# One wait for each gather of a group, on steps of VectorE, in a graph layer's edge loop

## The chip, the cores and the metric

The kernel runs on one core of a Trainium2 chip. The metric is the time of one execution on the device, in microseconds. The chip's engines run at the same time, each through its own list of instructions in order, and meet at semaphores: an instruction waits until a semaphore has reached a number, and another engine's instruction, or a finished DMA, counts it up.

## The reference

One layer of a graph network with 12500 nodes of 64 features and 400000 edges that are sorted by their target `dst`:

```python
m_in = concatenate([x[src], x[dst], edge_attr], axis=-1)      # 64 + 64 + 16 per edge
h = silu(m_in @ W1 + b1)
messages = silu(h @ W2 + b2)
agg = segment_sum(messages, dst, num_segments=12500)
x_new = silu(concatenate([x, agg], axis=-1) @ W3 + b3)
out = layernorm(x + x_new)
```

## The kernel before

The edges are cut into 390 groups of 1024 (8 tiles of 128) and one shorter last group. A group's edges have targets in a window of 48 neighbouring nodes. For each tile the kernel builds `edge_in`, 128 edges by 128 columns: 48 columns say by a one which target of the window the edge has, 64 hold the source node's features, 16 the edge's own. One matrix product with a table per window (`w_in`) then does the first layer. `edge_in` has 12 places (`S = 12`), so that a group's place is written again 12 groups later.

The source features of seven of the eight tiles are fetched by GpSimd: one indirect DMA a tile (a gather of 128 rows of 64 floats), line 519. Those of the eighth tile (`PICKED`) are picked on chip: TensorE multiplies all nodes' features by one-hot rows (line 1117, 13 pieces of two matmuls), and VectorE selects from the results in two rounds (`pick`, lines 876 and 880, which count `s_picked`, and 882). The picks of a group lie in two rounds spread over the steps; a step has two of them as a rule.

The loop is written out, one `step(g)` after the other, on each engine:
- TensorE: first layer of group g + 1 (lines 1072, 1073), transposes of g + 2 (line 1055, counted by `s_in_T`), the pieces of the pick, a wait for VectorE's `pair` of g, second layer of g + 1 (line 1078, `s_z2`), sums of the messages of g (line 1100).
- ScalarE: first silu of g + 1 (614), copy of the transposed inputs of g + 2 (610), the edge features of g + 4 (605), second silu of g + 1 (618).
- VectorE: bias of the second layer of g + 1 (line 811, `s_biased`), adding the sums of g (842), the one-hot columns of g + 4 (797, `s_oh`; `LEAD` is 4), then on the messages of g + 1 a sum (822, `s_every`), a mask (827, `s_masked`), a second sum (831) and the pair (834, `s_pair`), then one-hot rows for the pick (864) and the two picks.
- SyncE loads indices and edge features in chunks of 8 groups and a window's table each step.
- GpSimd gathers the first 12 groups at once, 93 gathers, and then, for each group v, waits until group v - 12 has been transposed, and gathers it (`refill`). For the first group of a chunk `fill` also waits for the chunk's indices.

TensorE's transposes of a group wait for all its gathers to have landed (`rows_landed`). Ahead of the loop, the nodes' terms are computed; behind each 24 steps a lot of finished nodes is normalised and stored.

Of the kernel before, what the change touches and what calls it, by code (L numbers as in the profile page):

```python
# [23 lines left out]
def gnn_layer(nc, x, src, dst, edge_attr, W1, b1, W2, b2, W3, b3, out):  # L24
# [9 lines left out]
    FULL = E // G  # L34
# [7 lines left out]
    OH, XS, EA = slice(0, WIN), slice(WIN, WIN + H), slice(WIN + H, P)  # L42
# [11 lines left out]
    S = 12  # L54
# [3 lines left out]
    LEAD = 4  # L58
# [26 lines left out]
    ROUNDS = 2  # L85
# [16 lines left out]
    def ended(n, r):  # L102

        return n * NP + max(j for j, (of, _) in enumerate(PIECES) if of == r)
# [20 lines left out]
    READ_IN = {}  # L125
# [9 lines left out]
    def tiles_of(g):  # L135
        return TT if g == FULL else T - picked(g)
# [8 lines left out]
    with ctx:  # L145
        def sb(name, shape, dt=F32):
            return ctx.enter_context(nc.sbuf_tensor(name, shape, dt))
# [4 lines left out]
        def sem(name):  # L152
            return ctx.enter_context(nc.semaphore(name))
# [6 lines left out]
        edge_in = sb("edge_in", [P, S, T, P])  # L160
        src_i = sb("src_i", [P, RING, CH, T], I32)
# [97 lines left out]
        s_src = [sem(f"src_loaded{q}") for q in range(RING)]  # L259
# [6 lines left out]
        s_xg = [sem(f"x_gathered{s}") for s in range(S)]  # L266
        s_eac = sem("ea_placed")
        s_rel = sem("dst_rel_made")
        s_oh = sem("onehot_made")
        s_in_T = sem("edge_in_transposed")  # L270
# [4 lines left out]
        s_biased = sem("z2_biased")  # L275
        s_msg = sem("messages_done")
        s_cut = sem("tail_cut")
        s_every = sem("tiles_summed")
        s_masked = sem("messages_masked")
        s_other = sem("second_node_summed")  # L280
        s_pair = sem("pair_made")
# [10 lines left out]
        s_picked = sem("rows_picked")  # L292
# [63 lines left out]
        def done(k, v):  # L356

            return k * B + (v + 1)

        def ring(v):  # L360

            return v // CH % RING, v % CH

        def loaded(k, v):
            return k * 16 + 16 * (v // B + 1)
# [134 lines left out]
        @block.gpsimd  # L500
        def _(pool):
            nc.gpsimd.memset(ident[:], 0.0).then_inc(s_ident, 1)
            pool.wait_ge(s_ident, 1)
            nc.gpsimd.affine_select(out=ident[:], in_=ident[:], compare_op=ALU.not_equal, fill=1.0, base=0,
                                    pattern=[[-1, P]], channel_multiplier=1).then_inc(s_ident, 1)
            nc.gpsimd.iota(iota[:], pattern=[[1, P]], base=0, channel_multiplier=0,
                           allow_small_or_imprecise_dtypes=True).then_inc(s_const, 1)


            nc.gpsimd.iota(early[:], pattern=[[P * PER_GROUP, Q]], base=-PER_GROUP * SETTLED, channel_multiplier=PER_GROUP,  # L510
                           allow_small_or_imprecise_dtypes=True).then_inc(s_const, 1)
            nc.gpsimd.iota(key_of[:], pattern=[[P, SETS]], base=0, channel_multiplier=1,
                           allow_small_or_imprecise_dtypes=True).then_inc(s_const, 1)
            nc.gpsimd.iota(place_of[:], pattern=[[P, PLACES]], base=0, channel_multiplier=0,
                           allow_small_or_imprecise_dtypes=True).then_inc(s_const, 1)

            def gather(indices, to_slot, tiles, arrived):
                for t in range(tiles):
                    pool.indirect_dma_start(  # L519
                        out=edge_in[:, to_slot, t, XS], out_offset=None, in_=x[:, :],  # L520
                        in_offset=bass.IndirectOffsetOnAxis(ap=indices[:, t:t + 1], axis=0),
                    ).then_inc(arrived, 16)

            def fill(k, v, tiles):
                q, column_of = ring(v)
                if column_of == 0:
                    pool.wait_ge(s_src[q], loaded(k, v))
                    pool.nop(nofuse=True)
                gather(src_i[:, q, column_of, :], v % S, tiles, s_xg[v % S])

            for g in range(S):
                fill(0, g, tiles_of(g))
            pool.wait_ge(s_flag, 1)
            general = pool.value_load(flags_i[0:1, 0:1], min_val=0, max_val=1)
            with pool.If(general == 0):
                def refill(k, v, tiles):

                    pool.wait_ge(s_in_T, done(k, v - S))
                    pool.nop(nofuse=True)
                    fill(k, v, tiles)  # L540

                for g in range(S, FULL):
                    refill(0, g, tiles_of(g))
                pool.wait_ge(s_in_T, FULL - S + 1)
                pool.wait_ge(s_tail, 16)
                gather(src_i[:, ring(FULL)[0], FULL % CH, :], FULL % S, TT, s_xg[FULL % S])
            with pool.Else():
                def gather_both(tiles):
                    gather(src_i[:, 0, 0, :], SRC, tiles, a_gath[SRC])
                    gather(dst_i[:, 0, 0, :], DST, tiles, a_gath[DST])  # L550

                with pool.Fori(0, FULL) as g:
                    pool.wait_ge(a_load, g * 48 + 48)
                    pool.nop(nofuse=True)
                    gather_both(T)
                pool.wait_ge(a_load, FULL * 48 + 48)
                gather_both(TT)
# [667 lines left out]
```

## Time and profile before

| | us |
|---|---|
| median of 3 runs | 4450.21 (4441.81 to 4459.27) |
| profiled execution | 4448.45 |
| its span, first to last instruction | 4446.6 |
| TensorE busy (matmuls) | 3728.8 (84%) |
| VectorE busy | 2767.7 (62%) |
| GpSimd busy | 2632.0 (59%) |
| ScalarE busy | 1055.3 (24%) |
| mean granted clock of TensorE | 0.899 of full speed |

How to read it: an engine's busy time is the union of its instructions' times. A matmul's end is modelled. What is idle before an instruction is put down to what ended it: an engine's instruction, "issue" where the profile shows nothing that was waited for, and "remote" where the semaphore came long after the instruction that counts it up had ended. GpSimd's instruction of a gather lasts as long as the making of its descriptors; the transfer follows.

### The profile page before, as it was taken

The page shows a single profiled execution, that of the slowest core. Times are in us where ns is not written, and L with a number is a line of the kernel's source. Part 1 is how long each engine was busy: PE and PEld are TensorE (multiplying, and loading weights), DVE is VectorE, ACT ScalarE, POOL GpSimd, SP SyncE. Part 2 cuts the span into 40 slices and gives each one's busy share as a digit, 9 for nine tenths or more (in the row PEclk, how much of TensorE's full clock was granted, in tenths as well). Part 3 has the DMA queues.
Part 4 walks back from the last instruction along what each step waited for, and adds up shares of the span by engine and source line. Part 5 has one row for each costly group of instructions (what it writes and reads, how often), then busy time and mean ns, then how long its engine had stood idle before and what let it go on. Part 6 is the DMA issues. An engine that isn't in the chain of part 4 may idle for free. (4 is left out here: it accounts for less than half of the span.)

```text
span 4446.6 us, 55765 instructions
## 1 busy us (share of the span) xinstructions
PE 3728.8 (84%) x19180; PEld 2764.2 (62%) x19180; DVE 2767.7 (62%) x4834; ACT 1055.3 (24%) x1714; POOL 2632.0 (59%) x2785
## 2 busy tenths in 40 slices
PE   1588888888888888888888889888888888888887
PEld 1366666666666666666666666666666666666665
DVE  2366666666666666666666666666666666666667
ACT  0222222222222222222222222222222222222223
POOL 7366656566666656666666666666666566666650
PEclk6698899999999899898999889899999999889888
DMA  4211111111111111111111111111111111111110
GB/s 99 61 28 34 32 28 34 33 34 28 34 34 28 34 33 30 32 28 39 28 33 28 34 34 29 34 34 34 28 28 39 28 35 34 30 32 28 38 23 10
DMA packets 323693, 149.52 MB, mean 34 GB/s; under 512 B 213054, under 2 KB 278623, under 8 KB 323414
## 3 DMA queue, kind: packets, MB, share of 16 engines
q0 software_dynamic: 88800, 91.11, 10.8%
q1 hardware_dynamic: 232774, 54.48, 5.7%
q8 instruction: 159, 2.61, 0.3%
q14 instruction: 120, 0.98, 0.1%
q10 hardware_dynamic: 1840, 0.34, 0.1%
HBM read 136.09 MB, written 9.62 MB: 33 GB/s over the span
## 5 line engine op out<-in xcount | busy, mean ns | idle before, releaser
L519 POOL DMA_INDIRECT edge_in<-in_x_dram,src_i x2775 | 2630.8, 948 | 1698.6 <-issue 912.9
L1117 PE MATMUL pick_ps<-parts,rows_T 128*128 128x512 f32 (+1 forms) x9100 | 2374.6, 414 | 275.9 <-issue 134.1
L1117 PEld LDWEIGHTS pick_ps<-parts,rows_T 128*128 128x128 f32 x9100 | 1760.6, 203 | 753.0 <-issue 229.5
L811 DVE TENSOR_TENSOR z_ps<-z_ps,b_rep 128x512 f32<-128x512 f32 x391 | 273.1, 698 | 1051.8 <-remote 714.6
L618 ACT ACTIVATE z_ps<-z_ps,zero_col 128x512 f32<-128x512 f32 x391 | 258.9, 662 | 2644.8 <-DVE z_ps L811 2065.2
L1055 PEld LDWEIGHTS in_ps<-ident,edge_in 128*128 128x128 f32 x3128 | 357.4, 146 | 590.2 <-issue 578.0
L1055 PE MATMUL in_ps<-ident,edge_in 128*128 128x128 f32 x3128 | 504.1, 292 | 208.9 <-issue 201.1
L1078 PEld LDWEIGHTS z_ps<-w_bd,h_T 128*128 128x128 f32 x3128 | 427.2, 200 | 70.6 <-DVE pair L834 35.4
L610 ACT COPY in_T<-in_ps 128x1024 f32<-128x1024 f32 x391 | 395.6, 1012 | 282.7 <-remote 242.0
L1078 PE MATMUL z_ps<-w_bd,h_T 128*128 128x128 f32 x3128 | 435.3, 284 | 30.8 <-DVE pair L834 28.4
L1073 PE MATMUL z_ps<-in_T,w_in 128*64 128x512 f32 x782 | 426.6, 621 | 31.8 <-issue 30.8
L1072 PE MATMUL z_ps<-in_T,w_in 128*64 128x512 f32 x782 | 419.3, 615 | 24.7 <-issue 20.9
L864 DVE TENSOR_TENSOR rows_T<-agg_ps,key_of 128x896 fp32r<-128x896 f32 x350 | 379.1, 1083 | 0.0
L882 DVE TENSOR_REDUCE edge_in<-kept 128x64 f32<-128x512 f32 x350 | 370.3, 1058 | 12.1
L880 DVE COPY_PREDICATED kept<-hot_place,pick_ps 128x512 f32<-128x512 int32 x350 | 255.0, 729 | 138.7 <-remote 100.1
L614 ACT ACTIVATE h_T<-z_ps,b_col 128x512 f32<-128x512 f32 x391 | 267.7, 685 | 310.1 <-remote 278.0
L827 DVE TENSOR_TENSOR z_ps<-z_ps,beyond 128x512 f32<-128x512 f32 x391 | 273.6, 700 | 13.4
L831 DVE TENSOR_REDUCE pair<-z_ps 128x64 f32<-128x512 f32 x391 | 270.3, 691 | 13.4
L822 DVE TENSOR_REDUCE every<-z_ps 128x64 f32<-128x512 f32 x391 | 268.4, 686 | 9.7 <-issue 3.4
L876 DVE TENSOR_TENSOR kept<-pick_ps,hot_place 128x512 f32<-128x512 f32 x350 | 240.1, 686 | 49.3 <-remote 29.3
L842 DVE TENSOR_TENSOR sums<-sums,agg_ps 128x48 f32 x391 | 79.9, 204 | 242.5 <-remote 198.6
L797 DVE TENSOR_TENSOR edge_in<-agg_ps,dst_rel 128x384 f32<-128x384 f32 x391 | 215.1, 551 | 0.4 <-issue 0.4
(104 smaller groups left out, 1200.9 us busy)
## 6 DMA issues: line engine op xcount, KB each, us to landing
edge_in<-in_x_dram,src_i POOLq DMA_INDIRECT x2775
ea<-in_edge_attr_dram SPq DMA_DIRECT2D x48, 512.0 KB
w_in<-node_terms SPq DMA_DIRECT2D x391, 12.0 KB
node_terms<-h_T SPq DMA_DIRECT2D x12, 256.0 KB
node_terms<-lot_T SPq DMA_DIRECT2D x12, 256.0 KB
y<-in_x_dram SPq DMA_DIRECT2D x15, 192.0 KB
term<-node_terms SPq DMA_DIRECT2D x15, 192.0 KB
out_dram<-y SPq DMA_DIRECT2D x15, 192.0 KB
```

Of the source, the lines that this page charges most:

```text
L519: pool.indirect_dma_start(out=edge_in[:, to_slot, t, XS], out_offset=None, in_=x[:, :], in_offset=bass.IndirectOffsetOnAxis(ap=indices[:, ...
L610: nc.scalar.copy(in_T[:, :, :], in_ps[:, :, :]).then_inc(s_in_c, 1)
L811: nc.vector.tensor_add(z2, z2, b2_rep[:, :].unsqueeze(1).to_broadcast([P, T, H])).then_inc(s_biased, 1)
L827: nc.vector.tensor_mul(messages, messages, beyond[:, v // CH % 2, v % CH, :].rearrange("p (a c) -> p c a", a=2).unsqueeze(3).to_broadcast( ...
L831: nc.vector.tensor_reduce(pair[:, v % 2, 1, :], z2_ps[:, :].rearrange("p (k f) -> p f k", f=H), AX.X, ALU.add).then_inc(s_other, 1)
L864: nc.vector.tensor_tensor(rows_T[:, n % ROW_SETS, :, :], agg_ps[:, KEYS].unsqueeze(1).to_broadcast([P, SETS, P]), key_of[:, :].unsqueeze(2 ...
L882: nc.vector.tensor_reduce(edge_in[:, TARGET[n] % S, PICKED, XS], kept[:, :, :].rearrange("p k f -> p f k"), AX.X, ALU.add).then_inc(s_row, 1)
L1055: last = nc.tensor.transpose(in_ps[:, t // HT, t % HT * P:(t % HT + 1) * P], edge_in[:, s, t, :], ident[:, :])
L1072: nc.tensor.matmul(z1_ps[0:H, :], w_in[:, v % NW, :], in_T[:, 0, :], start=True, stop=True)
L1073: nc.tensor.matmul(z1_ps[H:P, :], w_in[:, v % NW, :], in_T[:, 1, :], start=True, stop=True).then_inc(s_z1, 1)
L1078: last = nc.tensor.matmul(z2_ps[:, c * P:(c + 1) * P], h_T[:, c * P:(c + 1) * P], w2_bd[:, :], start=True, stop=True)
L1117: last = nc.tensor.matmul(pick_ps[at % PICK_BANKS][:, 0:(b - a) * H], rows_T[:, n % ROW_SETS, c, :], parts[:, j, a:b, :].rearrange("p k f ...
```

## The change

In the loop, group v is gathered in the shadow of step g = v - 7 of VectorE. Each of its gathers waits for one step of VectorE: the bias, the one-hot columns, the sum, the mask and the pair of step g, and then the picks that VectorE reads in step g. A gather beyond that list waits for the last entry again. The wait for TensorE's transposes, made 12 groups back, is gone. The gathers stand in the loop's own code now (line 553 of the changed kernel) and no longer in `fill`. Groups 0 to 11 and the other branch are as they were.

```diff
+                BEHIND = 7
+                assert LEAD < BEHIND < S - 2
+
                 def refill(k, v, tiles):
 
-                    pool.wait_ge(s_in_T, done(k, v - S))
-                    pool.nop(nofuse=True)
-                    fill(k, v, tiles)
+                    g = v - BEHIND
+                    by_step = [(s_biased, done(0, g + 1)), (s_oh, done(0, g + LEAD)), (s_every, done(0, g + 1)),
+                               (s_masked, done(0, g + 1)), (s_pair, done(0, g + 1))]
+                    reads = [n * ROUNDS + r + 1 for n, r in READ_IN.get(g, ())]
+                    by_step += [(s_picked, at) for at in reads]
+                    q, column_of = ring(v)
+                    if column_of == 0:
+                        pool.wait_ge(s_src[q], loaded(k, v))
+                    for t in range(tiles):
+                        made, count = by_step[min(t, len(by_step) - 1)]
+                        pool.wait_ge(made, count)
+                        pool.nop(nofuse=True)
+                        pool.indirect_dma_start(
+                            out=edge_in[:, v % S, t, XS], out_offset=None, in_=x[:, :],
+                            in_offset=bass.IndirectOffsetOnAxis(ap=src_i[:, q, column_of, t:t + 1], axis=0),
+                        ).then_inc(s_xg[v % S], 16)
 
                 for g in range(S, FULL):
                     refill(0, g, tiles_of(g))
-                pool.wait_ge(s_in_T, FULL - S + 1)
+                pool.wait_ge(s_pair, done(0, FULL - BEHIND + 1))
```

On GpSimd, where the loop begins (group 12), the order of before is this; `edge_in_transposed` is `s_in_T`:

```order
L534 TENSOR_LOAD flags_i [waits general_known]
L534 ISA x2
L535 COMPARE_AND_BRANCH
L519 DMA edge_in<-in_x_dram,src_i 128x64 [waits edge_in_transposed]
L519 DMA edge_in<-in_x_dram,src_i 128x64 x6
```

And after the change, at the same place; the names are those of the semaphores of VectorE's bias, one-hot columns, sum, mask, pair and picks:

```order
L534 TENSOR_LOAD flags_i [waits general_known]
L534 ISA x2
L535 COMPARE_AND_BRANCH
L553 DMA edge_in<-in_x_dram,src_i 128x64 [waits z2_biased]
L553 DMA edge_in<-in_x_dram,src_i 128x64 [waits onehot_made]
L553 DMA edge_in<-in_x_dram,src_i 128x64 [waits tiles_summed]
L553 DMA edge_in<-in_x_dram,src_i 128x64 [waits messages_masked]
L553 DMA edge_in<-in_x_dram,src_i 128x64 [waits pair_made]
L553 DMA edge_in<-in_x_dram,src_i 128x64 [waits rows_picked] x2
```

The first of seven waited, for TensorE; now each of the seven waits, for VectorE. At the end of GpSimd's part of the loop, ahead of the last group, before:

```order
L519 DMA edge_in<-in_x_dram,src_i 128x64 [waits edge_in_transposed]
L519 DMA edge_in<-in_x_dram,src_i 128x64 x6
L519 DMA edge_in<-in_x_dram,src_i 128x64 [waits tail_src_loaded,edge_in_transposed]
L519 DMA edge_in<-in_x_dram,src_i 128x64 x4
L535 UNCONDITIONAL_BRANCH
```

And after:

```order
L553 DMA edge_in<-in_x_dram,src_i 128x64 [waits pair_made]
L553 DMA edge_in<-in_x_dram,src_i 128x64 [waits rows_picked] x2
L519 DMA edge_in<-in_x_dram,src_i 128x64 [waits tail_src_loaded,pair_made]
L519 DMA edge_in<-in_x_dram,src_i 128x64 x4
L535 UNCONDITIONAL_BRANCH
```

The last group's five gathers now follow a step that lies seven, not twelve, groups back. The order of the other engines has the same instructions as before.

## Rows read from the trace of the kernel before

**Rows 1.** The page's first part: busy us, share of the span, instructions.
```profile
PE 3728.8 (84%) x19180; PEld 2764.2 (62%) x19180; DVE 2767.7 (62%) x4834; ACT 1055.3 (24%) x1714; POOL 2632.0 (59%) x2785
```

**Rows 2.** The gathers' line: count, duration ns min/median/max, first and last start us.
```profile
L519 POOL DMA_INDIRECT edge_in<-in_x_dram,src_i x2775: 942/947/1332, 4.0 to 4330.5; - x199
```

**Rows 3.** The bias step's line on VectorE, same columns.
```profile
L811 DVE TENSOR_TENSOR z_ps<-z_ps,b_rep x391: 680/700/715, 175.8 to 4428.0; 128x512 f32<-128x512 f32 x196
```

**Rows 4.** Table of waits: who waited, for whom, us in total, times, longest.
```profile
POOL edge_in L519 <- issue: 912.9, 2508, 5.7
DVE z_ps L811 <- remote: 714.6, 90, 13.3
...
POOL edge_in L519 <- PE in_ps L1055: 395.8, 113, 49.1
POOL edge_in L519 <- remote: 387.9, 153, 4.5
```

**Rows 5.** Timeline, a clean step: start us, us, engine, line [idle before, releaser].
```profile
1308.58 0.94 POOL L519 DMA_INDIRECT edge_in<-in_x_dram,src_i  x1 [2.55 <-PE in_ps L1055]
...
1312.99 1.05 PE L1078 MATMUL z_ps<-w_bd,h_T 128*128 128x128 f32 x8
...
1314.08 0.70 DVE L811 TENSOR_TENSOR z_ps<-z_ps,b_rep 128x512 f32<-128x512 f32 x1 [1.09 <-issue]
...
1314.81 0.66 ACT L618 ACTIVATE z_ps<-z_ps,zero_col 128x512 f32<-128x512 f32 x1 [5.55 <-issue]
...
1315.16 1.09 PE L1055 MATMUL in_ps<-ident,edge_in 128*128 128x128 f32 x8
...
1317.33 0.95 POOL L519 DMA_INDIRECT edge_in<-in_x_dram,src_i  x1 [0.30 <-issue]
...
1318.54 0.22 DVE L834 TENSOR_TENSOR pair<-every,pair 128x64 f32<-128x64 f32 x1
...
1320.01 1.02 ACT L610 COPY in_T<-in_ps 128x1024 f32<-128x1024 f32 x1 [0.81 <-remote]
1320.46 0.75 DVE L880 COPY_PREDICATED kept<-hot_place,pick_ps 128x512 f32<-128x512 int32 x1
1320.75 0.95 POOL L519 DMA_INDIRECT edge_in<-in_x_dram,src_i  x1 [2.47 <-remote]
...
1321.43 1.05 PE L1078 MATMUL z_ps<-w_bd,h_T 128*128 128x128 f32 x8
...
1322.52 0.70 DVE L811 TENSOR_TENSOR z_ps<-z_ps,b_rep 128x512 f32<-128x512 f32 x1 [0.23 <-PE z_ps L1078]
```

**Rows 6.** Timeline, the long step that follows: two groups gathered in one run.
```profile
1328.26 0.94 POOL L519 DMA_INDIRECT edge_in<-in_x_dram,src_i  x1 [0.31 <-issue]
1329.51 0.95 POOL L519 DMA_INDIRECT edge_in<-in_x_dram,src_i  x1 [0.30 <-issue]
...
1329.82 1.11 PE L1078 MATMUL z_ps<-w_bd,h_T 128*128 128x128 f32 x8
...
1337.01 0.95 POOL L519 DMA_INDIRECT edge_in<-in_x_dram,src_i  x1 [0.30 <-issue]
...
1340.51 1.11 PE L1055 MATMUL in_ps<-ident,edge_in 128*128 128x128 f32 x4 [0.34 <-issue]
1340.70 0.70 DVE L811 TENSOR_TENSOR z_ps<-z_ps,b_rep 128x512 f32<-128x512 f32 x1 [3.88 <-remote]
```

**Rows 7.** Timeline, a group that begins after a short pause.
```profile
272.76 0.95 POOL L519 DMA_INDIRECT edge_in<-in_x_dram,src_i  x1 [0.30 <-issue]
...
274.48 0.95 POOL L519 DMA_INDIRECT edge_in<-in_x_dram,src_i  x1 [0.77 <-remote]
...
275.29 1.11 PE L1078 MATMUL z_ps<-w_bd,h_T 128*128 128x128 f32 x8
...
285.26 0.70 DVE L811 TENSOR_TENSOR z_ps<-z_ps,b_rep 128x512 f32<-128x512 f32 x1 [3.21 <-remote]
```

**Rows 8.** Busy us and instructions of each engine in the long step; granted clock, DMA.
```profile
1322.50:1340.70 18.20, 12.24 (x63) 7.88 (x63) 7.94 (x18) 2.48 (x4) 11.80 (x13) 0.97 0.13 26
```

## The prediction

> **What bounds the kernel now.** I read the page first, then one line's instructions for the gathers and for VectorE's bias step, then the table of waits, and last the timeline of two neighbouring steps. The reader is to see this. TensorE is the busiest engine, 3728.8 of 4446.6 us [rows 1], so one looks for what keeps it from being full. The loop makes 391 bias steps on VectorE, the first at 175.8 and the last at 4428.0 us [rows 3]: 4252.2 us / 390 = 10.90 us a step. One undisturbed step is much shorter: the second-layer matmuls begin at 1312.99 and next at 1321.43, 8.44 us apart [rows 5]. The step after it takes 18.18 us, from 1322.52 to 1340.70 by the bias steps [rows 5, 6], and in it TensorE is busy for 12.24 of 18.20 us [rows 8]. So the loop is made of steps of some 8.4 us and of long ones, and the long ones are 2.5 us a step on average.
>
> The long step shows what is wrong. TensorE's second-layer matmuls begin at 1329.82 and last 1.11 us, but VectorE's bias step, which waits for them alone, begins at 1340.70: the result's semaphore came 9.8 us after the matmuls had ended [rows 6]. The table of waits calls this "remote": 714.6 us before the bias step in 90 waits [rows 4]. VectorE's own semaphores are not late: its bias step ends at 1314.78 and ScalarE's silu begins at 1314.81, in the middle of a run of gathers [rows 5].
>
> What GpSimd does at these times: it gathers without a break. A gather takes 947 ns [rows 2], and 0.30 us lies between two [rows 6], 1.25 us each, 7 a group as a rule: 8.75 us. In the clean step a run of eight began at 1308.58 and its last gather began at 1317.33. What TensorE ended at 1314.04, 5.5 us into the run, went out at once (bias step at 1314.08). What it ended at 1316.25, the transposes, went out at 1320.01 (the copy), 1.73 us after the last gather had ended at 1318.28; GpSimd waited for the same and gathered again at 1320.75, 0.74 us later [rows 5]. In the long step the wait was already met: between the gathers at 1328.26 and 1329.51 a group ends and the next begins, with 0.30 us between them. The run went on to 1337.96, and TensorE came free at 1340.51, 2.55 us later, after ten slow microseconds [rows 6]. A pause of 0.77 us is not enough: the group that began so, at 274.48, held what TensorE had ended at 276.40 until 285.26 [rows 7].
>
> So a run of seven is harmless with a pause of about 2 us behind it, and two groups in one run stop TensorE for some 10 us. GpSimd is never free: 2775 gathers, 93 of them ahead of the loop's waits, leave 2682 x 1.25 = 3353 us, and its waits for TensorE (395.8 + 387.9 us [rows 4]) are mostly those pauses. Per step: 8.75 us of gathers and 2.15 of pause make the 10.90.
>
> **The change, part by part.** It removes one wait a group for TensorE's transposes, made twelve groups back, and puts a wait and a nop ahead of each gather, for seven VectorE steps in the order in which VectorE makes them. All gathers stay, 2775, and so do all instructions of the other engines.
> - *The added waits themselves.* Some 2300 more on GpSimd. A wait that is already met costs nothing that can be seen: 0.30 us stands across the group border at 1329.51 as inside a group [rows 6]. An unmet one costs 0.74 us from the event to the gather [rows 5], with GpSimd idle. I take 0 where the gathers lag and 0.74 at the first of a group. Nothing but gathers is queued behind them; for those, TensorE's transposes wait five steps later, about 50 us, so no lateness of one step reaches them.
> - *The start of a group* moves from the transposes' semaphore to the bias step's end: second layer ended, then 0.70 us of bias step, then 0.74.
> - *The other six* wait for steps that VectorE makes within 6.4 us of the bias step where nothing holds it (bias ends at 1314.78, the pair at 1318.76, the second pick at 1321.21 [rows 5]), while GpSimd needs 8.45 us from the first start to the last end. Most waits are met when it comes to them, so the seven still go in one run. Spacing comes only from where VectorE itself waits for TensorE.
> - *The double run* is cut short: it can only go on as far as VectorE got without the held results, which I put at six gathers of the second group, as the seventh waits for a pick of that step's own matmuls.
> - *Ends of the loop.* Five steps without gathers are won at its start and as many lost at its end: 0.
>
> The sum is a cycle, from the end of one second layer, semaphore at once, t = 0. First gather at 0.03 + 0.70 + 0.74 = 1.47, last one ends at 1.47 + 6 x 1.25 + 0.95 = 9.92. TensorE ends the next second layer at 8.44, 7 us into the run; by [rows 5] it goes out between 9.9 and 11.6, and I take 10.6. The second group starts at 10.6 + 1.47 = 12.1, a pause of 2.2 us, clean. TensorE, which does not wait (it needs VectorE's pair, which came 4.7 us behind the second layer at 1314.04 [rows 5], and has 7 us of its own work before that), ends the third second layer at 16.9, 4.8 us into that run, and it goes out at once, as at 1314.04. So the third group follows without a pause at 20.8: six gathers, to 28.0. TensorE is slow from about 22 (ten us into the run, as in the long step) and free at 28.0 + 2.55 = 30.6; by then it has done most of its step, and I put the rest, mostly the second layer, at 1.4 us: 32.0. That is three steps in 32.0 us, 10.67 a step, against 10.90: 0.23 x 390 = 91 us less. The profiled execution took 4448.45, 1.85 around its span, and its median is 4450.21: 4448 - 91 = 4357, and I say 4360.
>
> Bounds of what the trace doesn't show, the pause behind a group after the change. From below: a run leaves 1.73 us to clear after eight gathers and 2.55 after fourteen, so 0.82 / 6 = 0.14 a gather at least, 7 x 1.39 = 9.7 us a step if every pause is used: 4448 - 1.2 x 390 = 3980. From above: each group's result is held to the run's end, 8.45 + 1.73 + 0.03 + 1.44 = 11.65 us: 4448 + 0.75 x 390 = 4740.
>
> A page speaks against the change from another side. A gather took 942 ns at least, 947 in the middle and 1332 at most [rows 2], beside every kind of VectorE instruction. The Trainium skill, "SBUF — State Buffer", section "Who interferes with whom", has GpSimd and VectorE share one port pair under an exclusive lock, so that a gather's descriptors wait for some VectorE operations; starting each gather as a VectorE step ends would put it right under the next one. By that, with a step's 0.7 us each, 4.9 us a step would be added; by the row, nothing, and I go by the row.
>
> **Rivals.**
> 1. *The pauses spread out and TensorE is no longer held.* For it: VectorE stops within a step when TensorE is held, so gathers stop soon, and each small wait clears something. Against it: the pause of 0.77 us cleared nothing [rows 7]. Step of 9.7 to 10.1 us: 3980 to 4140, say 4050.
> 2. *The wait for VectorE takes the place of the one for TensorE, and is longer (slower).* A group begins behind the bias step, so 0.73 us more lies between TensorE's result and the gather than now. Once the second layer regularly ends later than about 5.5 us into a run, each result is held to the run's end and each pause is 3.2 us in place of 2.15. Against it: at 8.44 us a step the phase drifts through the prompt part. 11.2 to 11.65 us a step: 4560 to 4740, say 4650.
> 3. *The gathers aren't what holds TensorE*, and order and length of runs change nothing: 4430 to 4465. For it speaks that in a clean step, too, gathers run beside TensorE. The same page of the Trainium skill has it in the same section that TensorE never waits on anyone at the memory; rows 5 to 7, where a result stands until the run ends, are against it as far as the holding goes, though they don't show by what.
>
> **How the numbers follow.** Forecast (4250 to 4470, with 4360 the likeliest): 0.42. Rival 1: 0.20. Rival 2: 0.27. Rival 3: 0.11. A change of 0.5%, 22 us, is about what a measurement of this kernel can tell from none (the three runs span 17 us). Faster by more, below 4428: 0.7 of the forecast and rival 1, 0.50. Within it: 0.15 of the forecast and most of rival 3, 0.14. Slower: rival 2 and the rest, 0.36. The range leaves out the lower third of rival 1 and the upper quarter of rival 2: 4050 to 4690.
>
> **What would show it.** In the timeline after, gathers of one group should still follow each other by 1.25 us with one pause of about 2 us a group, runs of 12 or 13 should stand about every third step where runs of 14 stand now, and the "remote" wait before the bias step should be more often and shorter (now 7.9 us each). Gathers standing singly, with that wait gone, would be rival 1; a pause near 3 us behind every group, rival 2. What would prove the whole wrong is TensorE held while GpSimd is idle, or flowing through an unbroken run of twelve.

## The result and the profile after

The change makes the kernel slower by 1%: 4491.81 us (median of 9 executions, 4481.48 to 4505.69) against 4448.93 us for the kernel before beside it (10 executions); the ratio is 1.0097, with a 95% interval from 1.0082 to 1.0113. Executed again on another occasion it gave 1.0109 [1.0086, 1.0133]. The profiled execution took 4495.2 us, 46.8 us more than that of before; its span is 4493.4 us. The mean granted clock rose from 0.899 to 0.908 of full speed, so the loss is not one of the clock.

The busy times are those of before to within 0.7% [rows 1]. From the page of the kernel after:

```profile
PE 3718.1 (83%) x19180; PEld 2779.1 (62%) x19180; DVE 2760.3 (61%) x4834; ACT 1061.8 (24%) x1714; POOL 2625.6 (58%) x2785
```

So the time is in waits. The lines of the bias step (L811 of before is L827 now) and of the loop's gathers (L519 is L553 now) of the kernel after: count, duration ns min/median/max, first and last start us.

```profile
L827 DVE TENSOR_TENSOR z_ps<-z_ps,b_rep x391: 684/699/871, 176.9 to 4474.8; 128x512 f32<-128x512 f32 x196
...
L553 POOL DMA_INDIRECT edge_in<-in_x_dram,src_i x2677: 938/944/1192, 219.1 to 4439.1; - x192
```

391 bias steps from 176.9 to 4474.8 us make (4474.8 - 176.9) / 390 = 11.02 us a step, where it was 10.90 [rows 3]: 0.12 x 390 = 46 us, the whole loss. Beside [rows 2], a gather lasts what it did. The table of waits of the kernel after (who waited, for whom, us in total, times, longest):

```profile
ACT in_T L626 <- remote: 634.9, 114, 10.6
DVE z_ps L827 <- remote: 478.6, 116, 9.9
...
POOL edge_in L553 <- DVE edge_in L813: 457.2, 140, 97.8
...
POOL edge_in L553 <- DVE z_ps L827: 178.7, 68, 5.0
POOL edge_in L553 <- DVE kept L896: 136.3, 47, 4.2
POOL edge_in L553 <- DVE every L838: 124.3, 122, 3.5
POOL edge_in L553 <- DVE kept L892: 120.7, 60, 4.1
```

A post is TensorE's counting up of a semaphore for a finished result; it is held, or late, when it comes well after the modelled end of the matmuls that it stands for. The "remote" wait ahead of the bias step, which such a held post makes, is more often and shorter, as forecast: 116 times, 4.1 us each, in place of 90 times, 7.9 us [rows 4]. But held posts now also stand ahead of ScalarE's copy of the transposes (L626). The same row of before:

```profile
ACT in_T L610 <- remote: 242.0, 103, 5.1
```

GpSimd's rows are not to be read by their names alone. Its sequencer takes up the wait of the next gather before the gather at hand begins, so a row can name the next gather's event (in the step shown below the wait for the one-hot columns ended at 1324.06 us, and the gather ahead of it, which waits for the bias, began at 1324.07). Counted by a gather's place in its group, the changed kernel has 242 pauses of over 0.4 us ahead of the first gather, which waits for the bias (577 us in all), 70 ahead of the second, which waits for the one-hot columns (111 us), 85 ahead of the seventh, which waits for the step's second pick (306 us), and none at the sum, the mask, the pair and the first pick. In before all pauses, 301 with 890 us, are ahead of a group's first gather. (The last, short group is not in these counts.)

How the steps are made up shows best in their lengths, from bias step to bias step, for the 370 steps from the seventh on, counted over the whole trace (runs of gathers are the stretches without a pause of over 0.4 us):

| | before | after |
|---|---|---|
| steps under 9.2 us | 169 | 86 |
| 9.2 to 11 us | 91 | 72 |
| 11 to 14 us | 33 | 152 |
| over 14 us | 77 | 60 |
| mean step, us | 11.01 | 11.18 |
| runs of 12 to 15 gathers | 74 | 68 |
| runs of 1 gather | 0 | 86 |
| pauses over 0.4 us: number, sum in us | 302, 894 | 398, 1001 |

The long steps did become fewer and shorter (the 95th percentile fell from 18.7 to 15.0 us). Against that, half of the clean steps, those under 9.2 us, are gone, and steps of 11 to 14 us stand in their place. One of those, in the timeline of the kernel after (start us, us, engine, line, [idle before, releaser]):

```profile
1310.10 0.94 POOL L553 DMA_INDIRECT edge_in<-in_x_dram,src_i  x1 [3.38 <-DVE kept L896]
1310.30 0.69 DVE L827 TENSOR_TENSOR z_ps<-z_ps,b_rep 128x512 f32<-128x512 f32 x1
...
1312.69 0.94 POOL L553 DMA_INDIRECT edge_in<-in_x_dram,src_i  x1 [1.66 <-issue]
...
1318.54 1.11 PE L1094 MATMUL z_ps<-w_bd,h_T 128*128 128x128 f32 x8
...
1320.17 0.94 POOL L553 DMA_INDIRECT edge_in<-in_x_dram,src_i  x1 [0.30 <-issue]
1320.76 0.86 PEld L1071 LDWEIGHTS in_ps<-ident,edge_in 128*128 128x128 f32 x8 [0.81 <-issue]
...
1322.60 0.70 DVE L827 TENSOR_TENSOR z_ps<-z_ps,b_rep 128x512 f32<-128x512 f32 x1 [3.93 <-remote]
...
1324.07 0.94 POOL L553 DMA_INDIRECT edge_in<-in_x_dram,src_i  x1 [2.95 <-DVE edge_in L813]
...
1327.28 1.05 PE L1094 MATMUL z_ps<-w_bd,h_T 128*128 128x128 f32 x8
...
1328.37 0.70 DVE L827 TENSOR_TENSOR z_ps<-z_ps,b_rep 128x512 f32<-128x512 f32 x1 [0.33 <-PE z_ps L1094]
```

TensorE ends the second layer at 1319.65. That is 7.0 us into the run of seven gathers that began at 1312.69, and the bias step starts only at 1322.60, 1.49 us after the run's last gather ended at 1321.11. The next gather comes another 1.47 us later, 0.77 us behind the bias step's end at 1323.30; its row names the one-hot columns, L813, which ended at 1324.02, 0.05 us before it, and for which the gather after it waits. So the step takes 12.30 us and the pause 2.95. In the clean step of before the second layer ended 5.5 us into the run, went out at once, and it was the transposes that were held, for which only ScalarE's copy and the next gathers waited [rows 5].

On GpSimd the same 47 us add up so: its first gather of the loop comes at 219.1 us in place of 169.9 (+49; group 12 now waits for a bias step, where it waited for the first transposes); from there to the end of the last gather it takes 4233 in place of 4162 us (+72: the pauses); and behind the last gather 41 us remain in place of 115 (-74, since fewer groups lie ready).

### The profile page after: what moved, and what is told of

Read it like the earlier page. It is cut to its first block and busy times, and to the rows that moved or that the text cites. A ratio compares the mean times of both kernels' runs of the same rounds, so it can differ in the third digit from the quotient of the medians.

```text
span 4493.4 us, 58017 instructions
## 1 busy us (share of the span) xinstructions
PE 3718.1 (83%) x19180; PEld 2779.1 (62%) x19180; DVE 2760.3 (61%) x4834; ACT 1061.8 (24%) x1714; POOL 2625.6 (58%) x2785
## 5 line engine op out<-in xcount | busy, mean ns | idle before, releaser
L553 POOL DMA_INDIRECT edge_in<-in_x_dram,src_i x2677 | 2530.4, 945 | 1788.2 <-issue 762.8
L1133 PE MATMUL pick_ps<-parts,rows_T 128*128 128x512 f32 (+1 forms) x9100 | 2232.8, 398 | 288.9 <-DVE kept L896 128.5
L1133 PEld LDWEIGHTS pick_ps<-parts,rows_T 128*128 128x128 f32 x9100 | 1673.6, 193 | 687.7 <-issue 138.7
L827 DVE TENSOR_TENSOR z_ps<-z_ps,b_rep 128x512 f32<-128x512 f32 x391 | 273.0, 698 | 848.9 <-remote 478.6
L1094 PE MATMUL z_ps<-w_bd,h_T 128*128 128x128 f32 x3128 | 528.1, 302 | 284.6 <-issue 263.2
L1094 PEld LDWEIGHTS z_ps<-w_bd,h_T 128*128 128x128 f32 x3128 | 480.2, 213 | 363.9 <-issue 311.1
L1071 PEld LDWEIGHTS in_ps<-ident,edge_in 128*128 128x128 f32 x3128 | 381.5, 154 | 403.5 <-issue 307.8
L626 ACT COPY in_T<-in_ps 128x1024 f32<-128x1024 f32 x391 | 395.9, 1013 | 714.4 <-remote 634.9
L1071 PE MATMUL in_ps<-ident,edge_in 128*128 128x128 f32 x3128 | 484.6, 303 | 14.9 <-issue 7.4
L1088 PE MATMUL z_ps<-in_T,w_in 128*64 128x512 f32 x782 | 482.8, 704 | 7.4 <-ACT in_T L626 4.3
L1089 PE MATMUL z_ps<-in_T,w_in 128*64 128x512 f32 x782 | 484.9, 705 | 0.7
L813 DVE TENSOR_TENSOR edge_in<-agg_ps,dst_rel 128x384 f32<-128x384 f32 x391 | 215.1, 551 | 0.2 <-issue 0.2
```

The source lines that it names most:

```text
L553: pool.indirect_dma_start(out=edge_in[:, v % S, t, XS], out_offset=None, in_=x[:, :], in_offset=bass.IndirectOffsetOnAxis(ap=src_i[:, q, c ...
L626: nc.scalar.copy(in_T[:, :, :], in_ps[:, :, :]).then_inc(s_in_c, 1)
L827: nc.vector.tensor_add(z2, z2, b2_rep[:, :].unsqueeze(1).to_broadcast([P, T, H])).then_inc(s_biased, 1)
L1071: last = nc.tensor.transpose(in_ps[:, t // HT, t % HT * P:(t % HT + 1) * P], edge_in[:, s, t, :], ident[:, :])
L1088: nc.tensor.matmul(z1_ps[0:H, :], w_in[:, v % NW, :], in_T[:, 0, :], start=True, stop=True)
L1089: nc.tensor.matmul(z1_ps[H:P, :], w_in[:, v % NW, :], in_T[:, 1, :], start=True, stop=True).then_inc(s_z1, 1)
```

## The experiments

Every time was taken beside the kernel before on the same chip and on the same occasion. On the first occasion before took 4497.81 us, on the other three 4447 to 4453 us, so ratios are compared.

**1. One wait a group, for VectorE's bias.** The start of the group moves as in the change; the other six waits are left out. (The wait ahead of the last group follows in this experiment and in 2, 9 and 12; those lines are not shown.)

```diff
-                    pool.wait_ge(s_in_T, done(k, v - S))
+                    pool.wait_ge(s_biased, done(0, v - 7 + 1))
```

> One wait a group, for VectorE's bias step seven groups behind, and none for the other six gathers. Theory A (the loss comes from where a group starts: behind the bias step, so that 0.7 us more lies between TensorE's result and the gathers): as slow as the change, 4480 to 4510 us, with 7-gather runs and a pause near 3 us. Theory B (the loss comes from the six added waits, which break runs into pieces that clear nothing): back to the kernel before, 4440 to 4460 us.

Measured: 4648.20 us, ratio 1.0337 [1.0314, 1.0359]. Its waits and one clean pause in its timeline:

```profile
POOL edge_in L519 <- DVE z_ps L811: 1005.3, 224, 99.5
```

```profile
1314.37 1.05 PE L1078 MATMUL z_ps<-w_bd,h_T 128*128 128x128 f32 x8
1314.62 0.94 POOL L519 DMA_INDIRECT edge_in<-in_x_dram,src_i  x1 [0.30 <-issue]
...
1317.17 0.70 DVE L811 TENSOR_TENSOR z_ps<-z_ps,b_rep 128x512 f32<-128x512 f32 x1 [4.13 <-remote]
...
1318.64 0.94 POOL L519 DMA_INDIRECT edge_in<-in_x_dram,src_i  x1 [3.08 <-DVE z_ps L811]
```

The run ends at 1315.56, the post comes 1.6 us later, then 0.70 us of bias and 0.77 us to the gather. Over the trace the median pause behind a run of seven is 3.09 us, against 2.34 in before: the price of the bias step is in it, 0.75 us. 101 runs are of 14 or 15 gathers (74 in before), and the pause behind one of 14 is 5.98 us (3.74). The wait behind the bias alone costs more than the whole change; the other six waits give most of it back.

**2. TensorE's transposes, seven groups behind.** The event stays, the distance is that of the change.

```diff
-                    pool.wait_ge(s_in_T, done(k, v - S))
+                    pool.wait_ge(s_in_T, done(k, v - 7))
```

> The wait for TensorE's transposes as before, one a group, but seven groups back in place of twelve. Theory A: 4440 to 4460 us, as before, since one group is released a step either way. Theory C (the lateness itself costs, as gathers now fall into the last steps and are missing in the first): 4480 to 4510 us.

Measured: 4460.59 us, ratio 0.9914 [0.9893, 0.9935]. The median pause behind a run of seven stays at 2.44 us. That the gathers come later costs nothing. Why it is 0.9% faster, 37 us, isn't settled. By the profiles about half of it lies at the ends of the loop: the first gather of the loop comes 26 us later than in the profile of before, and 44 us less remain behind the last gather. There are also fewer runs of 14 and more (56 for 75). The mean of its middle steps, 11.11 us, can't be set beside the 11.01 of before, which was profiled when it took 4448 us and not 4498.

**3. No gathers in the loop.** The loop's gathers of seven tiles a group are left out, with what waits for them; the sources' features are then those that the first twelve groups left.

```diff
+    def in_loop(g):
+        return tiles_of(g) if g < S or g == FULL else min(tiles_of(g), 0)
...
-            return sum(tiles_of(h) for h in range(g % S, g + 1, S))
+            return sum(in_loop(h) for h in range(g % S, g + 1, S))
...
-                    refill(0, g, tiles_of(g))
+                    refill(0, g, in_loop(g))
```

> Leaves out all gathers of the loop but those of the last short group, and TensorE's waits for them, so the source features of groups 12 to 389 are stale. If the gathers hold TensorE (theories A and B): steps of about 8.4 us with no remote wait, 176 + 390 x 8.4 + 19 = 3470 us, from 3400 to 3600. If something else holds it: above 4300 us.

Measured, one execution: 3518.22 us, a step of 8.58 us, a granted clock of 0.980. From its page:

```profile
PE 3340.4 (95%) x19180; PEld 2577.4 (73%) x19180; DVE 2787.0 (79%) x4834; ACT 1059.2 (30%) x1714; POOL 95.0 (3%) x108
```

TensorE has the same 19180 matmuls and is busy for 95% of a span that is 930 us shorter. In the loop no post of TensorE came over 0.3 us late, where 1319 of the 2294 that the trace has did in before. So it is the gathers that hold them; rival 3 is out.

**4. A short memset ahead of each gather of the kernel before.**

```diff
                 for t in range(tiles):
+                    if spaced:
+                        if spaces[0]:
+                            pool.wait_ge(s_space, spaces[0])
+                        nc.gpsimd.memset(spare[:, :], 0.0).then_inc(s_space, 1)
+                        spaces[0] += 1
                     pool.indirect_dma_start(
```

with `spare` of 128x64 values, and `spaced` true in the loop.

> The kernel before, with a memset of 128x64 on GpSimd ahead of each gather of the loop, so that gathers begin some 1.45 us apart in place of 1.25. If each gather leaves about 0.15 to 0.2 us of work behind that clears when GpSimd is idle: runs of any length no longer hold TensorE, steps of 7 x 1.45 = 10.2 us, 4100 to 4250 us. If it is the count of gathers in a run that holds it, or a run needs a real pause of 2 us behind it: 12.3 us a step, 4850 to 5000 us.

Measured: 4491.16 us, ratio 0.9988 [0.9972, 1.0004]. The memset took 0.17 us and fell into the 0.30 us between two gathers, so the interval grew from 1.25 to 1.28 us only, and the test of spacing failed. It is of use all the same: 2677 memsets between the gathers change neither the holding (1336 posts over 0.3 us late) nor the time.

**5. The change once more**, on the occasion of the next three.

> The changed kernel itself once more, beside the kernel before on the chip of the first four experiments, so that they and it can be compared by their ratios to before. Every theory: ratio 1.006 to 1.013, and a steady step near 11.18 us against 11.0 of before.

Measured: 4496.04 us, ratio 1.0109 [1.0086, 1.0133], as expected; its middle steps take 11.19 us.

**6. The change with its first gather waiting for the second layer itself.**

```diff
-                    by_step = [(s_biased, done(0, g + 1)), (s_oh, done(0, g + LEAD)), (s_every, done(0, g + 1)),
+                    by_step = [(s_z2, done(0, g + 1)), (s_oh, done(0, g + LEAD)), (s_every, done(0, g + 1)),
```

> The changed kernel with one edit: the first gather of a group waits for the second layer's matmuls (s_z2, a post of TensorE) in place of VectorE's bias on them, which comes 0.7 us later. Theory A (the loss is where the group starts): the groups whose first gather is held up by the bias start 0.7 us earlier, so 150 to 270 us less than the changed kernel, a ratio to before of 0.95 to 0.975. Theory D (in the changed kernel a group is paced by the steps behind its first gather, and what a run holds back is TensorE's post, so that z2 tells GpSimd nothing earlier when it matters): the time of the changed kernel within 30 us, ratio 1.003 to 1.017.

Measured: 4413.15 us, ratio 0.9927 [0.9904, 0.9950], 83 us less than the changed kernel. Theory D is out; theory A has the direction, but about half of its least price. Two rows of this kernel's waits:

```profile
POOL edge_in L553 <- PE z_ps L1094: 352.2, 97, 96.4
POOL edge_in L553 <- DVE every L838: 244.8, 254, 3.4
```

What is gained at the group's start is lost again in part at its second gather, which waits for the one-hot columns: 224 pauses stand there, 240 us in all, where the changed kernel has 70 and 111 us. The row names VectorE's sum, `every`, for the reason given above. One such gather begins at 1312.19, 0.77 us after the columns ended at 1311.42 and 0.17 us after the sum did at 1312.02, while an unmet wait costs some 0.75 us.

**7. Gathers 1.445 us apart.** As experiment 4, with a memset of 128x256 values.

```diff
+        spare = sb("spare", [P, 256])
```

> The kernel before, with a GpSimd memset of 128x256 values ahead of every gather in the loop, each waiting for the memset before it: gathers of a group come some 1.42 us apart in place of 1.25. Theory R (what holds TensorE's posts is a backlog that grows by about 0.19 us with every gather that follows at 1.25 us, and does not grow at 1.44): hardly a held post, no double runs, a step of 10.1 to 10.3 us (7 x 1.42 and the release), 4150 to 4280 us, and a mean clock above 0.92. Theory U (any unbroken run holds them, whatever its interval): the clean step grows by 1.2 us and the double runs stay, 4750 to 4950 us.

Measured: 4272.38 us, ratio 0.9609 [0.9579, 0.9640]: 4% less, with 0.33 us more work for GpSimd at each gather and a granted clock of 0.930. But the row of its bias step still has

```profile
  remote: 627.6, 154
```

and 1710 posts of TensorE came over 0.3 us late (406 posts over 5 us late in before, 474 here). The time is at the upper end of what theory R gave, and its "hardly a held post" missed: 1.445 us between gathers is not enough. Theory U is out as well.

**8. Gathers 1.66 us apart**, with 128x512 values.

> As the one before, with a memset of 128x512 values: gathers some 1.7 us apart, and GpSimd busy for 12 us or more in each step. Theory R: no held post at all, a step of 12 to 12.3 us set by GpSimd alone, 4850 to 4950 us, and releases of TensorE's posts within 0.1 us throughout. Theory U: holds of 10 us and more remain and the step is 13 us or more, over 5200 us.

Measured, one execution: 4650.67 us, middle steps of 11.53 us, which is 7 x 1.66 = 11.6 us of GpSimd. Not one post was held in the loop, as without gathers, though GpSimd gathered without a pause from 170 us to the end. That is theory R's rule. An unbroken run does not hold TensorE as such; the interval decides. The time came out below the forecast, which had put the interval at 1.7 us and 0.1 to 0.4 us a step on top of it.

**9. One wait a group, for the second layer.** As the first, 0.70 us of bias earlier.

```diff
-                    pool.wait_ge(s_in_T, done(k, v - S))
+                    pool.wait_ge(s_z2, done(0, v - 7 + 1))
```

> One wait a group as in the first experiment, but for the second layer's matmuls themselves (s_z2) and not for VectorE's bias behind them: the same place in the step, 0.7 us earlier. Theory A (a group that starts 0.7 us later makes the pause, and so the step, that much longer): the pause behind a run of seven falls from 3.09 us to 2.35 to 2.45 us, 277 pauses give back 190 us, and up to 300 if double runs become fewer; ratio to before 0.97 to 0.993. Theory P (it is the place in the step that costs, behind z2 in place of behind the transposes, not the 0.7 us): within 1% of the first experiment, ratio 1.024 to 1.044.

Measured: 4436.96 us, ratio 0.9973 [0.9957, 0.9989], and a median pause behind a run of seven of 2.29 us. Theory P is out: the same place in the step costs nothing when the bias isn't in between. It has no more clean steps than the changed kernel (78 of 370), so the loss of those is not the loss of time by itself. The gain over experiment 1, 0.036 of 4450 or 162 us, is a little below theory A's range; there are 78 runs of 14 or 15 gathers for 101.

```profile
POOL edge_in L519 <- PE z_ps L1078: 661.6, 174, 100.1
```

**10. The change with gathers 1.445 us apart**: the memset of 128x256 values between each wait and its gather.

```diff
                         pool.nop(nofuse=True)
+                        if spaces[0]:
+                            pool.wait_ge(s_space, spaces[0])
+                        nc.gpsimd.memset(spare[:, :], 0.0).then_inc(s_space, 1)
+                        spaces[0] += 1
                         pool.indirect_dma_start(
```

> The changed kernel with a memset of 128x256 values between each wait and its gather, so that gathers come 1.44 us apart at the closest, as in the seventh experiment (ratio 0.961 without the change). Theory A with a backlog (GpSimd needs 7 x 1.44 = 10.1 us a group of a step of 10.6, so whatever its waits cost it can hardly make up): 1 to 3% slower than the seventh experiment, ratio 0.97 to 0.99. Theory F (where the backlog hardly grows, it no longer matters where a group starts, nor on whom its gathers wait): the seventh experiment's time within 0.6%, ratio 0.955 to 0.967.

Measured: 4317.98 us, ratio 0.9693 [0.9677, 0.9709]: 0.9% above experiment 7, outside theory F's range and just below theory A's. Its pauses sum to 242 us against 158 in experiment 7.

**11. Gathers 1.55 us apart**, with 128x384 values.

> The kernel before with a memset of 128x384 values ahead of each gather in the loop: gathers some 1.55 us apart, between the seventh experiment (1.44 us, over a thousand posts of TensorE held) and the eighth (1.66 us, none held). Theory T (the backlog drains one gather in 1.45 to 1.5 us): no post held, a step of 10.85 us set by GpSimd alone, 4380 to 4410 us. Theory T2 (it drains one in 1.55 to 1.65 us): hundreds of posts are still held by over 0.3 us, the step is 11 us or more, over 4440 us.

Measured, one execution: 4353.79 us, no held post in the loop, middle steps of 10.75 us. Theory T's rule holds; the step is 0.1 us shorter than it had it, and with that the time 30 us below its range.

**12. Experiments 2 and 7 together.**

> The second and the seventh experiment together: one wait a group for TensorE's transposes, seven groups behind, and a memset of 128x256 values ahead of each gather. Theory 1 (the second's gain is of the loop's start and of its double runs, and adds to the spacing): 0.4 to 1% below the seventh, ratio 0.951 to 0.957. Theory 2 (with the spacing GpSimd is never early, so it makes no difference how far behind its wait is): the seventh's time within 0.4%, ratio 0.957 to 0.965.

Measured: 4263.31 us, ratio 0.9573 [0.9557, 0.9590], on the border of the two theories, and its interval overlaps that of experiment 7. Inconclusive.

**13. Gathers 1.50 us apart**, with 128x320 values.

> The kernel before with a memset of 128x320 values ahead of each gather in the loop: gathers some 1.50 us apart, between 1.445 us (over a thousand posts held) and 1.548 us (none). Theory T3 (the backlog drains one gather in less than 1.50 us): no post held by over 0.3 us in the loop, GpSimd alone sets the step, 2682 x 1.50 = 4020 us of gathers and some 200 us at the ends, 4200 to 4235 us, ratio 0.943 to 0.951. Theory T4 (it drains one in more than 1.50 us): hundreds of posts held, 4270 us and over, ratio above 0.957.

Measured: 4212.27 us, ratio 0.9469 [0.9439, 0.9499], as theory T3 had it. The bias step's row in this kernel has no "remote" any more:

```profile
L820 DVE TENSOR_TENSOR z_ps<-z_ps,b_rep x391: 686/700/700, 176.5 to 4200.7; 128x512 f32<-128x512 f32 x196
its engine sat idle before it (us, times) until:
  issue: 686.3, 260
  PE z_ps L1087: 348.8, 126
```

**14. Gathers 1.47 us apart**, with 128x288 values.

> The same with 128x288 values: gathers some 1.47 us apart. Theory T5 (the drain is one gather in 1.445 to 1.47 us): no post held, 2682 x 1.47 = 3940 us and 200 us at the ends, 4125 to 4160 us, ratio 0.926 to 0.935. Theory T6 (it is over 1.47 us): many posts held, and the time near that of the spacing of 1.445 us, 4230 to 4290 us, ratio 0.950 to 0.964.

Measured: 4143.68 us, ratio 0.9316 [0.9286, 0.9345], the time that theory T5 gave. Its rule holds but in part: 365 posts came over 0.3 us late, 4 of them over 5 us, so 1.47 us is about where the holding begins. GpSimd no longer pauses, and what TensorE ends in the middle of the run goes out at once. In the timeline:

```profile
1305.63 0.95 POOL L528 DMA_INDIRECT edge_in<-in_x_dram,src_i  x1 [0.17 <-issue]
...
1306.01 1.05 PE L1087 MATMUL z_ps<-w_bd,h_T 128*128 128x128 f32 x8
1307.10 0.70 DVE L820 TENSOR_TENSOR z_ps<-z_ps,b_rep 128x512 f32<-128x512 f32 x1 [4.85 <-PE z_ps L1087]
1307.11 0.95 POOL L528 DMA_INDIRECT edge_in<-in_x_dram,src_i  x1 [0.17 <-issue]
```

This kernel beats both: 6.8% below the kernel before and 7.7% below the changed one (0.9316 / 1.0097 = 0.923), with the wait for TensorE's transposes as it was.

**15. The change with gathers 1.50 us apart.**

> The changed kernel with a memset of 128x320 values between each wait and its gather, some 1.50 us apart at the closest. Theory A (the change costs by where its waits stand when TensorE's posts are held, and by nothing else): if no post is held, the steps follow GpSimd, its waits are over before it comes to them, and the time is that of the unchanged kernel with this spacing plus at most 50 us for the loop's later start, less what the shorter end gives back. Theory W (the waits on VectorE cost by themselves): 1% or more above it.

Measured: 4259.11 us, ratio 0.9576 [0.9537, 0.9615], 46.8 us above experiment 13. The loop's gathers have this row:

```profile
L561 POOL DMA_INDIRECT edge_in<-in_x_dram,src_i x2677: 949/950/1332, 218.0 to 4222.1; - x192
```

The first one comes at 218.0 us, 47.3 later than in experiment 13 (170.7); from the first to the end of the last gather both take as long (4011 and 4021 us), and behind the last 27.9 us remain in both. So the added waits cost nothing where no post is held, and theory A is right: what is left of the loss is the later start of the loop. That it is 1.1%, the size that theory W named, is the start alone.

## Why the prediction was wrong

The forecast was 4360 us and faster; measured were 4491.81 us and slower. That the time lies in the range of 4050 to 4690 is no merit of the mechanism: the range was drawn to take in most of rival 2. By its own steps:

- *What bounds the kernel* held: GpSimd's gathers hold TensorE's posts. Experiments 3, 13 and 14 show it: without late posts, or nearly so, the kernel takes 980, 236 and 305 us less than the kernel before beside it.
- *The double run is cut short*: it did happen. 59 runs are of 12 or 13 gathers (none in before), 9 of 14 or 15 (74 in before), and the long steps are shorter. But such runs (68 of 12 to 15 in some 380 groups) stand in every fifth or sixth step, and not in every third.
- *The sum's cycle* is the step that failed, and in it two terms. The first is the release of the second result: "by [rows 5] it goes out between 9.9 and 11.6, and I take 10.6", 0.7 us behind the run's last gather, with no reason for the value. In the step shown it came 1.49 us behind, and 1.3 us in the median of 65 second layers that a run of seven held. From the first gather of a group that starts behind a pause to that of the next such group are 11.43 us (median of 139, as from 1312.69 to 1324.07 above), where the cycle had 10.6. With 1.3 to 1.5 us in place of 0.7 the cycle makes 32.6 to 32.8 us for three steps, 10.9 us a step, all that before takes, and the gain is gone. Its own order, two groups behind a pause and a third without one, stands 54 times and takes 33.7 us (median), not 32.0.
- The second term is the third second layer, which "goes out at once". It does so in the rows above: it ends at 1328.33, 4.3 us into the run that began at 1324.07, and the bias step starts at 1328.37. But behind two groups that started after a pause the third began without one in 75 of 139 cases only; in the other 64 it waited again, as rival 2 had it for every group. Second layers that end less than 5.5 us into a run were 175 of 370 in before and are 71 now; held (the bias step begins over 0.3 us behind them, with VectorE idle) are 178, where 131 were. And the cycle follows the second layer's post alone. The late time of those posts, summed over the trace, fell from 816 to 418 us, while that of the transposes' posts rose from 804 to 1161 us and that of the picks' from 1100 to 1406. The cycle counted 10.67 us a step; 11.02 were measured.
- *The pauses.* Behind a run of seven the cycle had 2.2 us; the median after is 2.81. Behind a run of thirteen it had 32.0 + 1.47 - 28.0 = 5.5 us. But the cycle has 20 gathers where three groups have 21: the seventh of the third group is placed nowhere. In the kernel after it often stands alone between two pauses (34 times behind a run of 12 or more: medians of 4.04 us, the gather, 0.73 us, which are 5.7 us together), so the omission cost little.
- *The added waits*, costed at nothing where they are met: right (experiment 15).
- *Ends of the loop*, costed at 0: the loop's gathers start 49 us later and 74 us less remain behind the last one. With posts not held, where nothing can be made up, the start costs its 47 us in full.
- *The port.* The gathers last 944 ns in the median and 1192 at most, where they lasted 947 and 1332 [rows 2], and those that begin behind a pause last 942 ns in the median. So the lock of the shared port, which the prediction took from the Trainium skill ("SBUF — State Buffer", section "Who interferes with whom"), adds nothing here, as the row was read.

Rival 2 had the mechanism: the wait for VectorE replaces the one for TensorE and is a bias step longer. Experiments 1 and 9 differ in that bias alone, by 0.036 in the ratio, with a pause of 3.09 for 2.29 us; experiments 5 and 6 differ in it, by 0.018. Its price was for a kernel without the other six waits: experiment 1 measures 4648 us, which is 4598 by its ratio to the 4448 us of before, inside its 4560 to 4740. What it left out is what those waits give back, 0.024 of the time (1.0337 to 1.0097): they cut the double runs, the one thing of the forecast that worked. Where a group starts behind the second layer they give back 0.005 only. Put in a square:

| ratio to before | one wait a group | a wait each gather |
|---|---|---|
| starts behind the bias | 1.0337 | 1.0097 (the change) |
| starts behind the second layer | 0.9973 | 0.9927 |

Rival 1 said that spacing frees TensorE. The change does not space the gathers, its waits being mostly met when GpSimd comes to them, and 1349 posts are still late; but the mechanism is there, at an interval of 1.47 us and more (experiments 8, 11, 13, 14). The lower bound on the pause, 0.14 us a gather at least and so 1.39 us an interval, was read from the releases behind runs of eight and of fourteen; the drain is slower, near 1.47 us.

## What to carry to other kernels

Before a wait is moved to another engine's later step, count what lies between the old event and the new one on the engine that is held up: here 0.7 us of bias stood in the pause ahead of 242 of 377 groups. And where one engine's bursts hold up another, do not look for a better event to start the burst: measure the rate at which it stops holding, and pace it to that. A memset of 0.35 us ahead of each gather won 6.8%, where no choice of the wait won more than 0.9%.

## What the runs showed of the hardware

How often TensorE's posts are late depends on the interval of the gathers, and turns within 0.05 us. Counted over the loop, posts of TensorE that came more than 0.3 us behind the modelled end of their matmul, of those that the trace has (the kernel makes 2614, and most traces hold fewer); the middle step is the mean of 370 steps, and a time stands where there was one execution:

| interval of the gathers, us | late posts | middle step, us | ratio or time |
|---|---|---|---|
| no gathers | 0 of 2614 | 8.58 | 3518 us |
| 1.25 (before) | 1319 of 2294 | 11.01 | 1 |
| 1.28 | 1336 of 2281 | 11.13 | 0.9988 |
| 1.445 | 1710 of 2336 | 10.58 | 0.9609 |
| 1.47 | 365 of 1468 | 10.22 | 0.9316 |
| 1.50 | 0 of 1579 | 10.41 | 0.9469 |
| 1.55 | 0 of 1667 | 10.75 | 4354 us |
| 1.66 | 0 of 2048 | 11.53 | 4651 us |

From 1.47 us on the step is about seven intervals (7 x 1.47 = 10.3 us). A reading that fits, and that no run shows directly: something behind the gathers drains one in about 1.47 us, gathers that come faster pile up, and TensorE's posts wait until the pile is gone. VectorE's and ScalarE's posts don't: none came over 0.05 us late in any run. The reading fits the releases: behind a run of seven, 1.54 us; behind fourteen, 2.86 us (both medians of before), some 0.19 us for each gather more, near the 1.47 - 1.25 = 0.22 us by which each falls behind. It doesn't say why posts go out at once at a run's start, while a pile would already grow: of the second layers that end less than 5.5 us into a run of before 8 of 175 are held, of the others 123 of 195. What it is that piles up, no run shows. It is not the making of the descriptors, as the rows of the gathers last 0.95 us at every interval. Nor is it their transfers: in before a gather's last DMA packet ended 1.18 us behind its row at the first, the seventh and the fourteenth place of a run alike (medians). The Trainium skill, "Perfetto Trace Analysis", section "DMA Instruction — SWDGE (GPSIMD)", says that a gather's row ends when its last descriptor is written, and not when the DMA engines are done; the trace agrees, by those 1.18 us. The sentence of the Trainium skill that "PE and ACT never wait on anyone" ("SBUF — State Buffer", section "Who interferes with whom") is about the memory's ports; of ScalarE's posts no late one was seen, but TensorE's posts came late in 1319 of 2294 cases of the kernel before.

Open remain half of the 0.9% of experiment 2, what holds TensorE's posts, and whether a drain rate of another size holds for gathers of other rows, which wasn't tried.
